# Transposed scores and column-grouped values in a dilated attention with a routed MLP

## The diff under test

Scores with queries in partitions remain, for the maxima alone. VectorE places a unit's negated maxima as high and low float32r columns; TensorE turns them into rows, and VectorE copies these to SBUF. TensorE then makes the scores a second time with keys in partitions and adds the maxima by a matmul with a 0/1 matrix (`pick`). ScalarE's exponential of that is P transposed, written to SBUF as the values need it. At the unit's end TensorE multiplies by values padded to 32 columns, the four pairs of heads in four groups of 32 output partitions, and a second time by blocks of ones, which gives the row sums spread over the same rows. VectorE takes their inverse and normalises; GpSimd multiplies by the gate (VectorE in the last two units). Units are loaded into three buffers instead of two, unit 0 during the projections. All weight chunks' high parts in attention go to ScalarE. Loops over units are unrolled.

```diff
 # TensorE
-            def transpose_probs(g, hp):
...
-            def values(g, u, h, hp):
...
+            def scores(u, hp):
+                if hp == 0:
+                    pe.wait_ge(ld_unit[u % QBUF], 16 * 12 * (u // QBUF + 1))
                 for qb in range(2):
+                    n = 8 * u + 2 * hp + qb
+                    if n >= 2:
+                        pe.wait_ge(m_rdy, n - 1)
+                    pe.matmul(bank[6 + qb][:, :], q_st[u % QBUF][:, hp, qb * P:(qb + 1) * P],
+                              k_st[u % QBUF][:, hp, :], start=True, stop=True).then_inc(s_ps, 1)
+            def turn_maxima(u):
+                pe.wait_ge(mcol_rdy, u + 1)
+                if u:
+                    pe.wait_ge(mrow_rdy, u)
+                for qb in range(2):
+                    last = pe.transpose(bank[5][:, qb * P:(qb + 1) * P], mcol[:, qb, :].bitcast(F32), ident[:, :])
+                last.then_inc(mcol_ps, 1)
+            def scores_t(u, hp):
+                if hp == 0:
+                    pe.wait_ge(mrow_rdy, u + 1)
+                    pe.wait_ge(picks_rdy, 1)
+                for kb in range(2):
+                    n = 8 * u + 2 * hp + kb
+                    if n >= 4:
+                        pe.wait_ge(p_rdy, n - 3)
+                    for k in range(2):
+                        o = bank[n % 4][:, k * SEG:(k + 1) * SEG]
+                        keys = slice(k * SEG + kb * P, k * SEG + (kb + 1) * P)
+                        pe.matmul(o, k_st[u % QBUF][:, hp, keys], q_st[u % QBUF][:, hp, :], start=True, stop=False)
+                        last = pe.matmul(o, pick[:, 2 * hp + k, :], mrow[u % 2][:, :], start=False, stop=True)
+                    last.then_inc(st_ps, 1)
+            def stream_probs(u, c0, weights):
                 for k in range(2):
+                    for kb in range(2):
+                        for j in range(PAIRS):
+                            last = pe.matmul(bank[4][32 * j:32 * (j + 1), c0:c0 + SEG], weights(j, k, kb),
+                                             pT[(PAIRS * u + j) % PBUF][:, kb, k, :],
+                                             start=(k == 0 and kb == 0), stop=(k == 1 and kb == 1))
+                return last
+            def values(u):
+                pe.wait_ge(p_rdy, 8 * (u + 1))
+                if u:
+                    pe.wait_ge(o_ev, u)
+                stream_probs(u, 0, lambda j, k, kb: v_pad[:, 2 * u + kb, 2 * j + k, :])
+            def row_sums(u):
+                stream_probs(u, SEG, lambda j, k, kb: block1[:, k, :]).then_inc(pv_ps, 1)
...
+            for u in range(UNITS):
+                more = u + 1 < UNITS
+                if more:
+                    scores(u + 1, 0)
+                scores_t(u, 0)
+                scores_t(u, 1)
+                if more:
+                    scores(u + 1, 1)
+                scores_t(u, 2)
+                if more:
+                    scores(u + 1, 2)
+                scores_t(u, 3)
+                if more:
+                    scores(u + 1, 3)
+                values(u)
+                row_sums(u)
+                if more:
+                    turn_maxima(u + 1)
 # ScalarE
+            def exps(u, hp):
+                g = 4 * u + hp
+                for kb in range(2):
+                    n = 2 * g + kb
+                    sc.wait_ge(st_ps, n + 1)
+                    if kb == 0 and g >= PBUF:
+                        sc.wait_ge(pv_ps, (g - PBUF) // PAIRS + 1)
+                    sc.activation(pT[g % PBUF][:, kb, :, :], view(bank[n % 4], 2, SEG), ACT.Exp).then_inc(p_rdy, 1)
+            for u in range(UNITS):
+                exps(u, 0)
+                exps(u, 1)
+                if u:
+                    split_high(FRONT_CHUNKS + 2 * u - 1, 1, (FRONT_CHUNKS + 2 * u - 1) // 2)
+                exps(u, 2)
+                exps(u, 3)
+                split_high(FRONT_CHUNKS + 2 * u, 0, (FRONT_CHUNKS + 2 * u) // 2)
 # VectorE
+            for u in range(UNITS):
+                if u + 1 < UNITS:
+                    for hp in range(PAIRS):
+                        maxima(u + 1, hp)
+                    maxima_columns(u + 1)
+                    maxima_rows(u + 1)
+                inverse_sums(u)
+                normalise_values(u)
 # SyncE
-            for i in range(1, UNITS // 2):
-                for h in range(2):
-                    sp.wait_ge(s_ps, at(s_ps, 16 * i + 8 * h - 8))
-                    load_unit(2 * i + h, h)
...
+            for u in range(1, UNITS + 1):
+                for n in range(2):
+                    if u - 1 + QBUF < UNITS:
+                        if n == 0:
+                            sp.wait_ge(st_ps, 8 * u)
+                        load_unit(u - 1 + QBUF, (n, n + 1))
+                    finish(FRONT_CHUNKS + 2 * u - 2 + n)
```

More of the change, by code:

```diff
@@ L56 @@
 ROWS = T + SEG
+QBUF, PBUF = 3, 6
 BIG = 3.0e38
@@ L165, in build @@
         sb = zone.sb
[L166 to L179, removed]
+        v_pad = sb("v_pad", [P, UNITS * 2, GH, 2 * HDIM])
+        q_st = [sb(f"q_st{b}", [P, PAIRS, SEG], F32R) for b in range(QBUF)]
+        k_st = [sb(f"k_st{b}", [P, PAIRS, 2 * SEG], F32R) for b in range(QBUF)]
+        nmax = [sb(f"nmax{h}", [P, 2, GH]) for h in range(2)]
+        block1 = sb("block1", [P, 2, 2 * HDIM])
+        pT = [sb(f"pT{r}", [P, 2, 2, SEG]) for r in range(3)]
+        over = Zone(route.at, route.end)
+        ctx2 = Zone(over.at, over.end).sb("ctx2", [P, NSEG - 2, 2 * D])
+        pT += [over.sb(f"pT{r}", [P, 2, 2, SEG]) for r in range(3, PBUF)]
+        over = Zone(front0, front0 + 4 * KD * D * 4)
+        pick = over.sb("pick", [P, GH, P], F32R)
+        mrow = [over.sb(f"mrow{h}", [P, SEG], F32R) for h in range(2)]
+        mcol = over.sb("mcol", [P, 2, P], F32R)
+        rinv = over.sb("rinv", [P, SEG])
         slot_at = [slot0, slot1]
@@ L258, in build @@
         qk_stored = [sem(f"qk_stored{h}", 1) for h in range(2)]
-        ld_unit = [sem(f"ld_unit{h}") for h in range(2)]
-        vp_rdy = sem("vp_rdy")
-        s_ps = sem("s_ps", 9)
+        ld_unit = [sem(f"ld_unit{b}") for b in range(QBUF)]
+        s_ps = sem("s_ps")
         m_rdy = sem("m_rdy")
[L263 to L269, removed]
+        mcol_rdy, mcol_ps, mrow_rdy = sem("mcol_rdy"), sem("mcol_ps"), sem("mrow_rdy")
+        picks_rdy, masks_rdy = sem("picks_rdy"), sem("masks_rdy")
+        st_ps = sem("st_ps")
+        p_rdy = sem("p_rdy")
+        pv_ps = sem("pv_ps")
+        o_ev = sem("o_ev")
         gated = sem("gated")
@@ L283, in build @@
         ld_raw = [sem(f"ld_raw{h}") for h in range(2)]
-        hi_rdy, hi_odd, lo_rdy = sem("hi_rdy"), sem("hi_odd"), sem("lo_rdy")
+        hi_rdy, lo_rdy = sem("hi_rdy"), sem("lo_rdy")
         hl_st = [sem(f"hl_st{h}", 1) for h in range(2)]
@@ L342, in base_chunks @@
             return [BASE0 + n for n, at_h in enumerate(BASE_H) if at_h == H]
[L344 to L350, removed]
         HOT_H, HOTS = 13, 3
@@ L373, in store_qk, with load_unit @@
                              qk_hl[h][:, :, SEG:SEG + P].bitcast(F32)).then_inc(qk_stored[h], 16)
-            def load_unit(u, h):
-                tab = qk_tab[ds(u, 1), :, :, :].rearrange("u j (g r) t -> (u j) r g t", g=PAIRS)
-                for c in range(4):
+            def load_unit(u, halves):
+                b = u % QBUF
+                tab = qk_tab[u].rearrange("j (g r) t -> j r g t", g=PAIRS)
+                for c in range(2 * halves[0], 2 * halves[1]):
                     rows = slice(2 * HDIM * c, 2 * HDIM * (c + 1))
-                    sp.dma_start(q_st[h][rows, :, :].bitcast(F32), tab[2 * (c // 2)]).then_inc(ld_unit[h], 16)
+                    sp.dma_start(q_st[b][rows, :, :].bitcast(F32), tab[2 * (c // 2)]).then_inc(ld_unit[b], 16)
                     for k in range(2):
                         rows = slice(HDIM * (2 * c + k), HDIM * (2 * c + k + 1))
-                        sp.dma_start(k_st[h][rows, :, k * SEG:(k + 1) * SEG].bitcast(F32),
-                                     tab[1 + 2 * (c % 2)][k * HDIM:(k + 1) * HDIM]).then_inc(ld_unit[h], 16)
+                        sp.dma_start(k_st[b][rows, :, k * SEG:(k + 1) * SEG].bitcast(F32),
+                                     tab[1 + 2 * (c % 2)][k * HDIM:(k + 1) * HDIM]).then_inc(ld_unit[b], 16)
             def load_raw(c):
@@ L452, in _ @@
                     finish(2 * i + h - 2)
-            sp.wait_ge(pads_rdy, 1)
-            for h in range(2):
-                sp.wait_ge(qk_stored[h], at(qk_stored[h], 32))
-                load_unit(h, h)
+                if i == 2:
+                    sp.wait_ge(pads_rdy, 1)
+                    sp.wait_ge(qk_stored[0], at(qk_stored[0], 32))
+                    load_unit(0, (0, 2))
+            for u in range(1, QBUF):
+                sp.wait_ge(qk_stored[u % 2], at(qk_stored[u % 2], 32 * (u // 2 + 1)))
+                load_unit(u, (0, 2))
             for h in range(2):
@@ L554, in split_low @@
                                    ALU.subtract).then_inc(lo_rdy, 1)
```

(196 more changed lines are left out.)

12 lines of the change are left out of this document (removed).

## The program it belongs to

```python
# 16 heads of 16; group 0: segments of 256; group 1: segments of 512, every second token
q, k, v = ln(x) @ Wq + bq, ctx @ Wk + bk, ctx @ Wv + bv
for i, (s, r) in enumerate(((256, 1), (512, 2))):          # 8 heads each
    qi, ki, vi = (_seg(t) for t in (q, k, v))              # (b, n//s, s//r, 8, 16)
    scores = einsum('bnqhd,bnkhd->bnhqk', qi, ki) * 0.25
    o = einsum('bnhqk,bnkhd->bnqhd', softmax(scores), vi)
    # written back at its tokens; the others stay zero
x = x + (sigmoid(ln(x) @ Wg + bg) * o) @ Wo + bo
# then x = x + base_mlp(ln(x)) + sum over the top 2 of 8 experts of weight * expert(ln(x))
```

## The kernel as it stood

| | before |
|---|---|
| median of 3 runs | 693.53 us (691.25 to 695.04) |
| the profiled execution | 692.42 us, span 689.7 us |
| TensorE busy over the span | 621.9 us (90%) |
| VectorE, ScalarE, GpSimd busy | 376.0, 318.9, 253.1 us |
| moved by DMA | 137.95 MB, mean 200 GB/s |
| 102 to 234.5 us: TensorE, ScalarE, VectorE busy | 132.50, 108.82, 99.17 of 132.50 us |

### One profiled run, no edit

The page is one execution under the profiler, slowest core; times in us unless marked ns, Lnnn a source line. Parts: engine busy times, 40 slices in busy tenths (PEclk is TensorE's granted clock), DMA queues, the critical chain, the costliest instruction groups (busy, mean ns, idle before and its releaser), DMA issues.

```text
span 689.7 us, 14601 instructions
## 1 busy us (share of the span) xinstructions
PE 621.9 (90%) x4061; PEld 578.1 (84%) x4062; DVE 376.0 (55%) x860; ACT 318.9 (46%) x853; POOL 253.1 (37%) x212
## 2 busy tenths in 40 slices
PE   1999679999999844998999999999999999999993
PEld 1888568888888732888999999999999999999992
DVE  4664456787777556388998443333333333333331
ACT  1554668898898322553333333333333333333331
POOL 6465234344432445242322403343333333424321
PEclk9999799999999989999999999999999999999997
DMA  7799998999997797556565326764555583721212
GB/s 235 263 290 283 233 344 259 251 275 241 269 266 226 236 407 264 191 195 227 186 209 165 133 85 234 265 200 144 175 152 151 176 280 62 274 38 30 46 16 23
DMA packets 73827, 137.95 MB, mean 200 GB/s; under 512 B 8673, under 2 KB 44257, under 8 KB 73793
## 3 DMA queue, kind: packets, MB, share of 16 engines
q1 hardware_dynamic: 63520, 125.72, 56.1%
q0 software_dynamic: 7488, 10.23, 8.7%
q10 hardware_dynamic: 2784, 1.59, 0.9%
HBM read 82.46 MB, written 55.05 MB: 199 GB/s over the span
## 4 chain that ended last, share of the span: by engine, by line
PE 75%; DVE 8%; DMA 5%; SPq 4%; issue 4%; ACT 2%; ACTq 1%; POOL 0%; DVEq 0%; POOLq 0%
PE bank L944 11%; PE bank L1031 10%; PE bank L1032 9%; PE bank L1033 9%; PE bank L1059 5%; PE bank L933 5%; PE bank L1062 5%; PE bank L1043 5%; PE bank L1061 4%; PE bank L893 4%; PE bank L924 3%; PE bank L874 2%; DMA xn_tab<-xn 2%; SPq L383 2%; DMA k_st<-qk_tab 1%
## 5 line engine op out<-in xcount | busy, mean ns | idle before, releaser
L553 POOL TENSOR_TENSOR hl<-raw,hl 128x768 fp32r<-128x768 f32 x54 | 98.8, 1830 | 197.1 <-ACT hl L711 146.9
L1526 DVE TENSOR_TENSOR act<-sg,bank 128x384 f32<-128x384 f32 x110 | 57.2, 520 | 172.9 <-PE bank L1033 152.2
L789 ACT ACTIVATE sg<-bank 128x384 f32<-128x384 f32 x110 | 51.1, 464 | 170.7 <-PE bank L1033 170.6
L645 POOL DMA_INDIRECT out<-ye,toki x39 | 61.8, 1585 | 164.2 <-ACT ye L810 120.2
L1059 PE MATMUL bank<-ring,act_h 128*128 (+1 forms) x330 | 102.3, 310 | 5.2 <-DVE y_s L1551 3.9
L1031 PE MATMUL bank<-ring,xjh 128*128 x312 | 104.1, 334 | 3.1 <-issue 3.0
L1033 PE MATMUL bank<-ring,xjh 128*128 x312 | 100.7, 323 | 0.0
L1032 PE MATMUL bank<-ring,xjl 128*128 x312 | 100.7, 323 | 0.0
L944 PE MATMUL bank<-pT,vpad 128*128 128x256 f32 x384 | 91.8, 383 | 0.0
L730 ACT ACTIVATE prob<-bank,nmax 128x256 f32<-128x256 f32 x192 | 88.7, 485 | 6.5 <-DVE nmax L1288 5.2
L1062 PE MATMUL bank<-ring,act_l 128*128 (+1 forms) x330 | 90.6, 282 | 0.0
(11 more groups left out here) (170 smaller groups left out, 1158.6 us busy)
## 6 DMA issues: line engine op xcount, KB each, us to landing
split_tab<-hl SPq DMA_DIRECT2D x36, 704.0 KB, 4.3
ring<-split_tab SPq DMA_DIRECT2D x36, 704.0 KB, 6.8
raw<-L_ffn_exp_wgu SPq DMA_DIRECT2D x32, 352.0 KB, 4.5
split_tab<-hl SPq DMA_DIRECT2D x9, 768.0 KB, 3.9
ring<-split_tab SPq DMA_DIRECT2D x9, 768.0 KB, 10.3
q_st<-qk_tab SPq DMA_DIRECT2D x48, 128.0 KB, 3.8
k_st<-qk_tab SPq DMA_DIRECT2D x96, 64.0 KB, 3.8
ring<-split_tab SPq DMA_DIRECT2D x9, 640.0 KB, 11.3
```

What stands on the lines that cost most here:

```text
L553: pool.tensor_tensor(hl[r][:, 1, :], raw[r][:, :], hl[r][:, 0, :].bitcast(F32), ALU.subtract).then_inc(lo_rdy, 1)
L645: pool.indirect_dma_start(out[:, :], bass.IndirectOffsetOnAxis(toki[:, t:t + 1], 0), ye[t % DEEP][:, :], None, compute_op=ALU.add).then_in ...
```

## Timing with the edit

New time over old: 0.9944, so faster.

The changed kernel takes 689.95 us (median of 14 runs, 688.2 to 693.62) against 694.1 us for the kernel before in the same runs: a ratio of 0.9944, with a 95% interval of 0.9928 to 0.9961. That is 4 us faster, where 680 us and 13 us of gain were forecast. The profiled execution has a span of 688.0 us (before 689.7).

The account below looks back on a forecast made before the run. A unit's chain of 10.5 us, with transfers the next bound, was to give 11 to 11.5 us a unit: about 10 us gained over twelve, 5 at the start, less 2 at the end, 13 in all: 680 us, between 664 and 712.

Parts of the forecast that it names:

- the pace of twelve units: Attention units: 11 to 11.5 us each instead of 12.3, a gain of about 10 us over twelve.
- the start: Start of attention: loading three units ahead, the first during the projections, saves about 5 us.
- the end: End of attention: the longer chain there gives 2 us back.
- The least sure step: Values and sums on TensorE: four column groups run at once, both taking 3.5 us a unit instead of 13.8.
- The strongest way to the other side: Values and sums: column groups one after another, unit some 19 us, kernel about 765; slower in all 0.24.
- A chain of 10.5 us: Attention unit: eight exponentials and a weight split 5.8 us, then values, sums, maxima's turn and copy about 4.7.
- the transfers: Attention: the next bound, busy all the time at 273 GB/s, same bytes a unit; 11 to 11.5 us a unit expected.
- four small operations: VectorE in a unit: with eight maxima of 683 ns, about 7.3 us together, no limit.
- the last stretch: Transfers between 105 and 225 us: only the last stretch was said to have room.

## Review

### Why the prediction was wrong: the pace came, its price at both ends was left out

The forecast was 680 us, 13 us of gain: 10 from the pace of twelve units (a unit is 256 queries of eight heads), 5 from the start, less 2 at the end. Measured were 689.95 us against 694.1. In the traces the same three terms are 7.9 us at the last multiplication by the gate, nothing at the start, and 5 lost at the end: 2.9 are left.

- **Column groups at once: right.** The least sure step was that the four column groups of values and sums would run together, 3.5 us a unit against 13.8 in turn. The trace shows 3.66 us for the 32 matmuls; with the same matmuls issued group by group they took 8.17 us, and the kernel 729.68 us in its one run. The Trainium skill, "TensorE: Matmul & The Clock Gate", section "Measured speedup vs the span model", gives 2.38 times for three column tiles. That the tiles overlap agrees with this trace, where four give 3.8 times the rate of the 128-column matmuls (32 times 0.43 us against 3.66). The strongest way to the other side, 765 us with the groups one after another, was not put to the test: issued group by group, two groups still ran at a time, each matmul of a group at its 0.43 us.
- **The unit's pace: right in size by luck, wrong in cause.** A chain of 10.5 us was forecast, stretched to 11 to 11.5 by the transfers. The unit takes 11.44 us (12.46 before), but the limit was VectorE's inverse of the row sums: counted among "four small operations", it takes 1.75 us for 256 queries where the multiplication beside it takes 0.42, and the next unit's maxima and scores wait behind it. With the inverse cut to 32 queries a unit took 10.9 us on the mean (10.5 to 11.8; the whole kernel 687.53 us), and the chain ran through transfers. The transfers were the second limit, not the first. Nor was the last stretch the only one in which they had room, as was forecast: in the kernel before their share was 0.77 from 200 to 225 us too.
- **The start: the step that failed first.** Loading three units ahead was to save 5 us. TensorE did start 3.4 us earlier (first scores at 69.61 instead of 72.99 us) and had two units done at 101.6 us instead of 111.97. But the fourth unit's load stands in SyncE's queue behind the 4.3 MB of the first weight set, and TensorE waited 9.63 us for it; at 111.7 us both kernels are level. The kernel before had waited 4.22 us for its third unit behind the same set: a third buffer moved the wait by one unit, and did not remove it. Prefetch depth was counted, the queue ahead of the prefetch was not. With that set loaded after units 9 to 11 instead, the wait vanished and the kernel took 681.84 us, a ratio of 0.9806 (in its trace the first store of normalised tokens lands 7.35 us earlier than in the changed kernel).
- **The end: the term that was too small.** The longer chain at the end was to give 2 us back. The attention ends 7.9 us earlier, and 2.9 us are left at the first store of normalised tokens (251.0 against 253.94 us): 5 are given back. The last weight chunk is loaded and split only after the last exponential, and the constants, the load of the second set and that store queue up behind it. The clock adds nothing to that store: TensorE idles 3.0 us after the last values and then works at a granted 0.53 for 3.5 us, near the lower level of 1.2 GHz, where the same projections ran at 1.00 before; but the tokens are ready at 236.4 us even so, and the queue takes their store only at 238.1. With the second set's load and the constants ahead of the last chunk the store landed at 244.7 us, 18.4 us behind the last gate (23.0 in the changed kernel, 18.1 before), and the kernel took 686.14 us, a ratio of 0.9895.
- **The main cause of the 4 us.** A unit is 1 us shorter (11.44 against 12.46), because values and sums of four column groups cost 3.66 us (where they took 8.17, a unit took 16.0) and no transpose is left; what the transposes alone are worth was not tested. Over the ten units after the common point at 111.7 us that makes 9.3 us at the last product (225.0 against 234.3 us) and 7.9 at the last gate, since the inverse stands between the two; the end hands back 5 of these (2.9 are left; the medians differ by 4.1, the spans of the two profiled executions by 1.7). The 10 us that the earlier start had gained are lost whole in one wait for transfers. Both losses are shown by the runs that removed them. They do not add up: with both orders changed the kernel took 683.02 us (0.9856). There the DMA share was 1.00 from 50 to 242 us and the chain ran through weight chunks, but the second set's load also had to wait until 222.7 us for the first set's last pieces. Whether the transfers' bytes or this order limit the kernel near 682 us stays open.

### What to carry to other kernels

When a change speeds up one stage, follow what its engines then wait for: here a prefetch that stood behind a 4.3 MB load gave back all that an earlier start had won, and a chunk that moved behind the stage's last exponential took back 5 of the 7.9 us that the pace had gained. Price every new instruction on the engine that links two units by its own kind, not by the size of its neighbours: an inverse cost four times a multiplication. Where matmuls fill only 32 output partitions, let neighbours go to different column groups.

### What the runs showed of the hardware

- An inverse on VectorE of 128x256 from PSUM takes 1.75 us, a product of the same size 0.42 us.
- A float32 matmul over 256 moving columns takes 0.43 us behind one of the same column group, into 32 columns as into 128. With neighbours in four groups the records of all four start within 0.02 us, and 32 matmuls take 3.66 us (0.114 each); issued four at a time group by group they take 8.17 us, as each group's last two run beside the next group's first two.
- Two VectorE instructions on 128x16 in SBUF took 1.82 and 1.20 us instead of 0.17 where a GpSimd operation on tensors had started just before them: they end as GpSimd's do (1.83 us from 123.05 and 1.27 us from 124.83 in the run with the first set late). Behind GpSimd's iota they kept 0.17 and 0.18 us (from 74.89 us in the run with both orders changed). The Trainium skill, "SBUF — State Buffer", section "Summary: rules for kernel authors", says that of VectorE and GpSimd the second to issue blocks until the first is done, where VectorE has two SBUF inputs while GpSimd reads SBUF, or uses both ports. The trace agrees for the second of the two, which has two SBUF inputs; whether the first, a cast, uses both ports is not shown. A unit grows by 0.4 us with it (11.85 against 11.43).
